# A four-stage network kernel: first scores behind nine stack copies, and a re-ordered joint between linear attention and slots

### Which function is being tuned?

```python
x = x + ga * _L0_attn_ref(h, ...)     # softmax attention
x = x + gb * _L0_ffn_ref(h, ...)      # experts
...
# _L1_attn_ref: linear attention
q2 = q * q; k2 = k * k                # q, k centred
q2 = q2 / (q2.sum(2) + EPS); q2 = _l2norm(q2, -1)
k2 = k2 / (k2.sum(2) + EPS); k2 = _l2norm(k2, -2)
kv = einsum('bnc,bnd->bcd', k2, v)
t2 = einsum('bnc,bcd->bnd', q2, kv) / sqrt(N)
return (v + t2) @ Wln + bln
...
# _L1_ffn_ref: slots
xn = rms_norm(x, gamma_x); se = rms_norm(slot_embeds, gamma_slot)
logits = einsum('bsd,etd->bset', xn, se)
dispatch = softmax(logits, axis=1)
slots = einsum('bsd,bset->betd', xn, dispatch)
processed = gelu(slots @ w1) @ w2
combine = softmax(logits.reshape(b, s, e * t), -1)
out = einsum('bnd,bsn->bsd', processed, combine)
```

### What does the change do?

At the start: attention's steps go by group, pair of blocks and then half of the tokens, so that the first two steps need blocks 0 and 1 alone; nine copies raise `stack`, the other six `stack2`, which TensorE waits for at step 2; for the first batch the copies are dealt anew to SyncE (8) and ScalarE (7). The zeros of `kblk[1]` go from VectorE to GpSimd, in four pieces; `ones_r` is made late in attention; GpSimd multiplies `wo_b` one window earlier. At the joint: the order of the slots' first norm, tokens, logits and maxima against the linear attention's last steps is changed on GpSimd, VectorE, ScalarE and TensorE, the row of `bln` is added in a function of its own, the modulation works in place in `ht`, and in slot window 1 the tokens are transposed behind the sums of the slots.

```diff
-        STEPS = [(g, t, ip) for g in range(HG) for t in range(TB) for ip in range(2)]
+        STEPS = [(g, t, ip) for g in range(HG) for ip in range(2) for t in range(TB)]
-        STACKED = 3 * (HB + 1) * 16
+        STACKED, STACKED2 = 9 * 16, 6 * 16
...
-        COPIES = [("qk_hi", 0, i) for i in (None, *range(HB))] + [("qk_hi", 1, i) for i in (None, *range(HB))] + [("qk_lo", 2, i) for i in (None, *range(HB))]
+        COPIES = [("qk_hi", 0, None), ("qk_hi", 1, None), ("qk_hi", 0, 0), ("qk_hi", 0, 1), ("qk_hi", 1, 0), ("qk_hi", 1, 1), ("qk_lo", 2, 1),
+                  ("qk_lo", 2, None), ("qk_lo", 2, 0), *(("qk_hi", n, i) for n in range(2) for i in (2, 3)), ("qk_lo", 2, 2), ("qk_lo", 2, 3)]
...
+            done = s["stack" if i in (None, 0, 1) else "stack2"]
...
-                    if b == 1:
+                    if b == 0:
                         pool.wait_ge(loads["wo"], 16)
...
+                for i in range(HB):
+                    nc.gpsimd.memset(kblk[1][0:M_ROW, i, :, :].bitcast(F32), 0.0).then_inc(s["blocks"], 1)
                 low(1, 1)
...
                 for name, n, i in COPIES:
-                    if i not in (2, 3):
+                    if i in (None, 0, 2) and (name, i) != ("qk_lo", 0):
                         stack_copy(sp, 0, name, n, i)
...
                     if n == 3:
+                        nc.vector.tensor_copy(T["ones_r"][:, :], T["ones"][:, :]).then_inc(first["ones"], 1)
...
-                nc.vector.memset(kblk[1][0:M_ROW, :, :, :].bitcast(F32), 0.0).then_inc(s["blocks"], 1)
...
-                dve.wait_ge(first["const"], 5)
-                nc.vector.tensor_copy(T["ones_r"][:, :], T["ones"][:, :]).then_inc(first["ones"], 1)
...
                 for name, n, i in COPIES:
-                    if i in (2, 3):
+                    if i in (1, 3) or (name, i) == ("qk_lo", 0):
                         stack_copy(act, 0, name, n, i)
...
+                    if k == 2:
+                        pe.wait_ge(s["stack2"], STACKED2 * (b + 1))
...
+            if q + 1 == STEPS:
+                L.slots.pool_norms(pool, 0)
             pool_queries(pool, q - 1)
-        L.slots.pool_norms(pool, 0)
+        L.slots.pool_next_rstd(pool)
         pool_kernel(pool, STEPS - 1)
-        L.slots.pool_next_rstd(pool)
         pool_queries(pool, STEPS - 1)
...
             vector_kernel(dve, q - 1)
+            if q + 1 == STEPS:
+                L.slots.vector_sums(dve, 0)
+            vector_scaled(dve, q)
             if q + 2 <= STEPS:
                 dve.wait_ge(s["n_h0"], NT * (q + 1))
...
             else:
-                dve.wait_ge(s["ht_ps"], STEPS)
-                L.slots.vector_modulated(dve, 0)
+                L.slots.vector_norms(dve, 0)
+                L.slots.vector_tokens(dve, 0)
                 L.slots.vector_stats(dve, 1)
-            vector_scaled(dve, q)
+            vector_query_sums(dve, q - 1)
+            vector_shifted(dve, q)
             if q + 2 < STEPS:
                 vector_offsets(dve, q + 2)
-            if q + 1 == STEPS:
-                L.slots.vector_sums(dve, 0)
-            vector_query_sums(dve, q - 1)
-            vector_shifted(dve, q)
+            elif q + 2 == STEPS:
+                L.slots.vector_modulated(dve, 0)
+        L.slots.vector_low(dve, 0)
         vector_kernel_norm(dve, STEPS - 1)
-        L.slots.vector_norms(dve, 0)
-        L.slots.vector_tokens(dve, 0)
+        L.slots.vector_modulated(dve, 1)
         vector_kernel(dve, STEPS - 1)
-        L.slots.vector_low(dve, 0)
         vector_output(dve, STEPS - 2)
-        L.slots.vector_modulated(dve, 1)
         L.slots.vector_token_maxima(dve, 0)
+        L.slots.vector_slot_maxima(dve, 0)
         vector_query_sums(dve, STEPS - 1)
-        L.slots.vector_slot_maxima(dve, 0)
         vector_output(dve, STEPS - 1)
...
             if q + 1 < STEPS:
                 scalar_apply(act, q + 1)
+            else:
+                L.slots.scalar_squares(act, 0)
             scalar_keys(act, q)
...
+        if q + 1 == STEPS:
+            L.slots.tensor_tokens(pe, 0)
         for k in range(SB):
             for t in range(TB):
                 last = nc.tensor.matmul(kv_ps[:, k * D:(k + 1) * D], k2[:, TB * k + t, :], ar[:, TB * k + t, :],
...
+            tensor_shift(pe, q)
             tensor_states(pe, q)
-        L.slots.tensor_tokens(pe, 0)
         L.slots.tensor_token_logits(pe, 0, 0)
         L.slots.tensor_token_logits(pe, 0, 1)
+        L.slots.tensor_slot_logits(pe, 0)
         tensor_read(pe, STEPS - 1)
-        L.slots.tensor_slot_logits(pe, 0)
...
-            nc.vector.scalar_tensor_tensor(h0[:, t, :], x, N["mv"][:, t, 0:1], row("scr", b), ALU.subtract, ALU.mult).then_inc(s["h1"], 1)
+            nc.vector.scalar_tensor_tensor(ht[:, t, :], x, N["mv"][:, t, 0:1], row("scr", b), ALU.subtract, ALU.mult).then_inc(s["h1"], 1)
...
-            if fresh:
+            if fresh and tail:
                 tensor_tokens(pe, b, par)
...
+            if fresh and not tail:
+                tensor_tokens(pe, b, par)
```

More of the change, by code:

```diff
@@ L237, in attention @@
         s = sems("a", ["w_" + n for n in LATER] + ["p_" + n for n in FIRST] + [c + "_" + n for c in "bnf" for n in NORM_SEMS] +
-                 ["ht_ps", "ht", "ht_hi", "ht_lo", "v_ps", "v", "qk_ps", "qk_hi", "qk_lo", "stack", "max",
+                 ["ht_ps", "ht", "ht_hi", "ht_lo", "v_ps", "v", "qk_ps", "qk_hi", "qk_lo", "stack", "stack2", "max",
                   "s_ps", "nm_hi", "nm", "mt_ps", "mt", "st_ps", "pt", "pv", "us", "ut_ps", "rec", "o",
@@ L279, in stack_copy @@
             eng.wait_ge(s[name], b + 1)
+            done = s["stack" if i in (None, 0, 1) else "stack2"]
             if i is None:
                 c = (0, 2, 1)[n]
-                eng.dma_start(qs[b % DEEP][c * STACK:(c + 1) * STACK, :, :].bitcast(F32), src[:, 0, :].bitcast(F32)).then_inc(s["stack"], 16)
+                eng.dma_start(qs[b % DEEP][c * STACK:(c + 1) * STACK, :, :].bitcast(F32), src[:, 0, :].bitcast(F32)).then_inc(done, 16)
             else:
@@ L285, in stack_copy @@
                 eng.dma_start(kblk[b % DEEP][r:r + DK, i, :, :].bitcast(F32),
-                              src[i * STACK:(i + 1) * STACK, 1, :].bitcast(F32)).then_inc(s["stack"], 16)
+                              src[i * STACK:(i + 1) * STACK, 1, :].bitcast(F32)).then_inc(done, 16)
         def parts(b, inner):
@@ L366, in window @@
                         if b == 0:
-                            sp.wait_ge(s["blocks"], 1)
+                            sp.wait_ge(s["blocks"], HB)
                         if b == 1:
@@ L417, in low @@
                     need(dve, s["stack"], STACKED * b)
+                    need(dve, s["stack2"], STACKED2 * b)
                     nc.vector.tensor_tensor(qk_lo[:, :, :], qk[:, :, :], qk_hi[:, :, :].bitcast(F32), ALU.subtract).then_inc(s["qk_lo"], 1)
@@ L578, in high @@
                     need(act, s["stack"], STACKED * b)
+                    need(act, s["stack2"], STACKED2 * b)
                     nc.scalar.activation(qk_hi[:, :, :], qk[:, :, :], ACT.Copy).then_inc(s["qk_hi"], 1)
@@ L1504, in scalar @@
                 scalar_front(act, q + 1)
-            else:
-                L.slots.scalar_squares(act, 0)
             scalar_queries(act, q)
@@ L1548, in tensor_keys, with tensor_shift @@
         last.then_inc(s["ka"], 1)
-    def tensor_states(pe, q):
+    def tensor_shift(pe, q):
         pe.wait_ge(s["ar"], q + 1)
@@ L1555, in tensor_states @@
         last.then_inc(s["bln"], 1)
+    def tensor_states(pe, q):
         pe.wait_ge(s["rk2"], q + 1)
@@ L1584, in tensor @@
         tensor_transposed(pe, 1)
+        tensor_shift(pe, 0)
         tensor_states(pe, 0)
@@ L1715, in vector_modulated @@
         for t, x in enumerate(tiles(b)):
-            nc.vector.scalar_tensor_tensor(h0[:, t, :], x, N["mv"][:, t, 0:1], row("scr", b), ALU.subtract, ALU.mult).then_inc(s["h1"], 1)
+            nc.vector.scalar_tensor_tensor(ht[:, t, :], x, N["mv"][:, t, 0:1], row("scr", b), ALU.subtract, ALU.mult).then_inc(s["h1"], 1)
         dve.wait_ge(s["h1"], TB * (b + 1))
         for t in range(TB):
-            nc.vector.scalar_tensor_tensor(ht[:, t, :], h0[:, t, :], N["rstd"][:, t:t + 1], row("shr", b), ALU.mult, ALU.add).then_inc(s["ht"], 1)
+            nc.vector.scalar_tensor_tensor(ht[:, t, :], ht[:, t, :], N["rstd"][:, t:t + 1], row("shr", b), ALU.mult, ALU.add).then_inc(s["ht"], 1)
     def vector_sums(dve, b):
```

### Where does the old version spend its time?

How to read it: one execution, slowest core, us unless ns; L and a number is a source line. 1 busy time by engine, 2 the same in 40 slices (tenths; PEclk the granted TensorE clock), 3 DMA queues, 4 the chain that set the end, 5 groups by cost and what they waited for, 6 DMA issues and landing times. The chain is left out here.

```text
span 552.6 us, 8772 instructions
## 1 busy us (share of the span) xinstructions
PE 491.7 (89%) x2965; PEld 387.5 (70%) x2965; DVE 402.0 (73%) x1061; ACT 307.9 (56%) x511; POOL 168.3 (30%) x182
## 2 busy tenths in 40 slices
PE   4598899999998699988999999999886999999984
PEld 4465666666665467767777778877775888888873
DVE  6878688888877596887787786667865777777621
ACT  2587577777676446555655655456412566655530
POOL 5311222222121544454456465653121011111000
PEclk9999799999999699999999999999957999999989
DMA  3532023122310020000000000000000000000020
GB/s 103 160 103 96 30 73 96 54 78 74 119 51 2 25 77 1 0 1 2 0 1 1 1 1 1 2 0 1 1 1 0 1 2 0 0 1 2 1 68 9
DMA packets 14509, 17.10 MB, mean 31 GB/s; under 512 B 2506, under 2 KB 12420, under 8 KB 14468
## 3 DMA queue, kind: packets, MB, share of 16 engines
q1 hardware_dynamic: 14084, 16.26, 9.4%
q10 hardware_dynamic: 384, 0.33, 0.2%
HBM read 9.22 MB, written 1.07 MB: 19 GB/s over the span
## 5 line engine op out<-in xcount | busy, mean ns | idle before, releaser
L944 POOL TENSOR_TENSOR aw_lo<-aw,aw_hi 128x512 fp32r<-128x512 f32 x68 | 88.9, 1314 | 69.8 <-ACT aw_hi L1110 69.6
L500 DVE TENSOR_REDUCE a_mx<-a_ring 128x2 f32<-128x512 f32 x128 | 85.3, 685 | 24.6 <-PE a_ring L711 24.0
L591 ACT ACTIVATE a_pt<-a_st 128x512 f32<-128x512 f32 x128 | 74.1, 596 | 32.6 <-PE a_st L737 31.0
L1028 DVE TENSOR_TENSOR su<-sg,t_c 128x512 f32<-128x512 f32 x68 | 46.5, 684 | 32.4 <-PE t_c L1178 17.8
L711 PE MATMUL a_ring<-a_kblk,a_qs 96*128 96x512 f32 x128 | 64.0, 506 | 5.7 <-DMA a_kblk<-a_qk_lo 2.6
L1105 ACT ACTIVATE sg<-t_b 128x512 f32<-128x512 f32 x68 | 40.4, 594 | 48.0 <-PE t_b L1178 47.1
L1110 ACT ACTIVATE aw_hi<-aw 128x512 fp32r<-128x512 f32 x68 | 42.5, 627 | 30.1 <-DVE aw L1037 29.3
L737 PE MATMUL a_st<-a_qs,a_kblk 128*128 128x256 f32 x256 | 55.0, 299 | 4.6 <-ACT a_qs L583 2.4
L737 PEld LDWEIGHTS a_st<-a_qs,a_kblk 128*128 128x128 f32 x256 | 47.4, 196 | 16.2 <-ACT a_pt L591 7.3
L1037 DVE TENSOR_TENSOR aw<-su,t_a 128x512 f32<-128x512 f32 x64 | 43.9, 688 | 6.1 <-POOL aw_lo L944 0.5
L711 PEld LDWEIGHTS a_ring<-a_kblk,a_qs 96*128 96x128 f32 x128 | 26.0, 205 | 26.8 <-DVE a_mx L500 15.2
(11 more groups left out here) (294 smaller groups left out, 1169.7 us busy)
## 6 DMA issues: line engine op xcount, KB each, us to landing
a_qs<-a_qk_hi SPq DMA_DIRECT2D x16, 128.0 KB
a_kblk<-a_qk_hi SPq DMA_DIRECT2D x60, 32.0 KB
a_raw<-in_gu_dram SPq DMA_DIRECT2D x2, 576.0 KB, 3.8
a_qs<-a_qk_lo SPq DMA_DIRECT2D x8, 128.0 KB
a_wmod<-in_gu_dram SPq DMA_DIRECT2D x2, 512.0 KB, 3.6
a_kblk<-a_qk_lo SPq DMA_DIRECT2D x30, 32.0 KB
out_dram<-x SPq DMA_DIRECT2D x1, 896.0 KB, 5.7
x<-in_L_attn_q_dram SPq DMA_DIRECT2D x1, 768.0 KB, 4.5
```

Of the source, the lines that this page charges most:

```text
L500: nc.vector.tensor_reduce(mx[:, qt, g, 2 * ip:2 * ip + 2], ring[k % 2][:, :, :], AX.X, ALU.max).then_inc(s["max"], 1)
L591: nc.scalar.activation(pt[:, g % 2, nt, 2 * ip:2 * ip + 2, :], st[k % 2][:, :, :], ACT.Exp, scale=ATTN_SCALE).then_inc(s["pt"], 1)
L944: nc.gpsimd.tensor_tensor(aw_lo[:, n % HL, :], aw[:, n % AW, :], aw_hi[:, n % HL, :].bitcast(F32), ALU.subtract).then_inc(s["aw_lo"], 1)
L1028: nc.vector.tensor_tensor(su[:, n % SU, :], sg[:, n % 2, :], u_ps[n % 2][:, :], ALU.mult).then_inc(s["su"], 1)
```

### How fast was the old version?

| what | value |
|---|---|
| time, median of 3 | 551.53 us |
| the profiled execution's own time | 554.41 us |
| its span | 552.6 us |
| PE busy | 491.7 us (89%) |
| DVE busy | 402.0 us (73%) |
| ACT busy | 307.9 us (56%) |
| POOL busy | 168.3 us (30%) |

### What was predicted before the run?

The prediction took chains between engines, not one full engine, to bound the kernel at attention's start and the joint: 551.5 - 1.7 - 5.3 = 544.5 us, range 540.5 to 548.5.

### Did it help?

New time over old: 0.9846, so faster.

The kernel after takes 544.61 us (median of 4 runs, 543.54 to 545.00); the kernel before, beside it, took 552.12 us (550.55 to 554.21). The ratio on record is 0.9846, with a 95% interval of 0.9814 to 0.9878: 1.5% faster. The profiled execution spans 543.2 us, where that of before spanned 552.6. Of all the runs told of here one, the longest of the kernel with the joint undone (554.71 us), was in a slow state, and its ratio leaves it out.

What follows compares the result with a forecast made beforehand.

Steps and rivals of the forecast that it cites:

- 1.7 us at attention's start: Attention's start: gain counted from ScalarE's fill of the other two block rows ending near 30.0 instead of 31.7 us.
- 5.3 us at the joint: Linear attention to slots: gain counted from first slot logits behind token logits and tokens about 4 us sooner.
- the change acts at two places: Attention's start and the joint: the kernel waits there on chains between engines; 1.7 and 5.3 us counted.
- TensorE's first scores: Attention's start: with nine copies needed instead of fifteen, scores can start near 18.4 us, about 3 us sooner.
- ScalarE's fill of the block rows: Attention's start: fill of the other two ends near 30.0 instead of 31.7 us.
- the first row maxima wait for the fill: Attention's start: first row maxima and all exponentials wait for ScalarE's fill of two stacks, 24.5 to 31.7 us before.
- the slots' first tokens: Joint: tokens come about 4 us sooner, the norm no longer waiting on GpSimd for another power.
- the additions of the negated maxima: Joint: they should come at 411 to 413 us, before at 417.8.
- the reciprocals of the first slots: Joint: VectorE's reciprocals near 419 to 421 us, before at 425.4, since the last linear output must come first.
- this lead lasts to the end: From the joint on: the joint's 5.3 us is subtracted in full from the total time.
- what the forecast named as a possibility: Joint: clock may stay high longer, adding 1 to 2 us, or low stretch moves onto slots' matmuls, taking as much away.

### Why was the prediction right about the time, and only in part about the cause?

The forecast was 544.5 us, from 551.5 less 1.7 us at attention's start and 5.3 us at the joint between linear attention and slots; measured were 544.61 us. That the total is met so closely is luck: a term as large as either of these was left out, and the joint was put too high. By the traces the gain of 9.4 us between the two profiled executions is made up of about 4.4 us from one line that moves a product on GpSimd, 3.5 us from the joint and 1.4 us from the start.

**The main cause was not in the sum.** The forecast said that the change acts at two places, the start and the joint, and that step failed. The largest single part of the gain is that GpSimd's product of `wo_b` moved one window earlier, which the sum gave nothing. In the kernel before, TensorE waited for it at the last step of attention's window 1, for 3.4 us (the chain there: ScalarE and GpSimd make the high and the low part of the next tokens, GpSimd's 2.34 us product follows at 54.3 us, TensorE goes on at 56.7 us), though the first matmul that reads the product comes eleven steps later, at step 10 of window 2. Behind the wait its granted clock was 0.50 from 58 to 62 us. VectorE negates the row maxima twice in each window; from the second negation of window 1 to the first of window 2 the kernel before took 15.2 us and the kernel after 10.1 us. These 5.1 us, less 0.7 us that the early product costs in window 0 (below), are the 4.4. With that one line moved alone the whole kernel took 548.65 us beside 553.45 us, a ratio of 0.9892 (0.9864 to 0.9920), or 6.0 us; with it alone put back in the kernel after, the ratio rose from 0.9846 to 0.9892, or 2.5 us, and the same stretch took 14.4 us. So the whole times put the line between 2.5 and 6.0 us, around what the traces show. With the product left late and only TensorE's wait moved to where the product is read, the stretch took 10.3 us and the kernel 543.74 us beside 552.98 us: so it is TensorE's early wait, and not GpSimd's work or VectorE's, that cost the time.

**The start: right in mechanism and size, not visible in the total.** TensorE's first scores were forecast at 18.4 us and came at 19.2 (they wait for the last of the nine copies to land); ScalarE's fill of the block rows of the key stacks was forecast to end at 30.0 and ended at 30.3, against 31.65 before. The 1.35 us of the fill are what is left of 2.2 us at the scores: with fifteen copies instead of nine the second negation of window 1 came 1.4 us later in two comparisons and 1.8 us in the kernel with the start undone alone, and 1.7 us was forecast. One reading was too wide: the forecast had the first row maxima wait for the fill, but in the kernel before VectorE reduced and negated them from 22.2 to 29.9 us, beside it. What stood behind the fill was ScalarE's copy of the negated maxima (31.68 us before, 30.33 after), and with it the exponentials. The early product then took 0.7 us back by holding VectorE's negation, 2.37 us instead of 0.18; with the product behind the negation those 0.7 us returned. In the measured times the start shows nothing: with it undone alone the ratio was 0.9845 against 0.9846, each with an interval over 0.6% wide. Whether the rest is lost further on or hidden in the spread wasn't settled.

**The joint: right in order, too large in four profiles of five.** Against the entry of the joint (ScalarE's square of the last keys) the slots' first tokens were forecast about 4 us sooner and came 5.0 us sooner, the additions of the negated maxima 5 to 7 and 6.6 us, and the reciprocals of the first slots 4 to 6 and 4.8 us. The step that failed here is that this lead lasts to the end. The clock did what the forecast named as a possibility: it stayed high through the first logits, and was then low from 402 to 419 us, so that the next window's logits ran at half speed, where before they ran at full speed from 425 us on. Windows of the kernel after:

```profile
402.00:404.00 2.00, 2.00 (x10) 2.00 (x11) 2.00 (x3) 0.00 (x0) 0.00 (x0) 0.50 0.00 0
...
416.00:418.00 2.00, 2.00 (x10) 1.90 (x9) 0.81 (x5) 0.02 (x1) 0.89 (x2) 0.50 0.00 0
418.00:420.00 2.00, 2.00 (x12) 1.71 (x12) 1.39 (x2) 1.86 (x2) 0.00 (x0) 0.75 0.00 0
420.00:424.00 4.00, 4.00 (x21) 2.97 (x20) 3.88 (x12) 2.44 (x5) 0.00 (x0) 1.00 0.02 4
```

That gave 1.3 us back and left 3.5. Other profiles bear the clock out as the reason: from the reciprocals to the `proc` matmuls of the next slot window the three kernels with the old order took 8.1 us, four with the new order and the low clock 9.3 to 9.5, and the one with the new order whose clock was full again from 414 us on took 8.1. With the joint undone alone the ratio was 0.9910 against 0.9846, or 3.5 us, give or take 2.7; from the entry to the end the profiles put the joint at 3.5 to 4.1 us in four kernels and at 7.1 us in the one whose clock came back early. A second wait, not forecast, stands ahead of the linear attention's last read: it needs the bank whose values VectorE adds to `x`, and waited 1.97 us for that.

**The sum of the parts.** By the ratios, 6.0 us (the product alone) and 3.5 us (the joint) are already more than the 8.5 us of the whole; with intervals of 1.5 us either way for the one and 2.7 for the other, the parts can't be added more finely than that.

### What carries over to other kernels?

Look for the longest single waits of the engine that sets the pace over the whole trace, also where the diff touches only a line or two: a wait of 3.4 us for a product that was needed eleven steps later was worth about 4 us, more than either of the two places that the change was made for. Put a semaphore wait directly ahead of the instruction that reads the data; then it hardly matters where the producing engine finds the time. A total that agrees with the forecast doesn't show that its terms are right; the start times of the same instruction in both traces do.

### What did the runs show of the hardware?

A GpSimd instruction can hold a small VectorE instruction for its whole length. The first instruction of VectorE's negation, 128x16 with one tensor as input, took 0.18 us alone and 2.37 us beside GpSimd's 2.37 us product of 128x1024, from 36.15 to 38.52 us. The second, with two tensors as inputs, took 2.24 to 2.30 us beside the product in four other kernels (the kernel before, and those with the product late, with TensorE's wait moved and with the joint undone), and 0.17 to 0.18 us with the product out of its way. By the Trainium skill, page "SBUF — State Buffer", section "SBUF: two separate sides", VectorE and GpSimd share one pair of ports as an exclusive lock for the whole instruction, and the later of the two fully blocks; this holds where the VectorE instruction works in a two-port mode, or where it has two inputs in SBUF and the GpSimd instruction reads SBUF. The trace agrees for the instruction with two inputs, at 2.24 to 2.30 us against 0.18; the one with one input was held as long, and in which mode it worked no trace here shows.

A wait of TensorE can cost more than its length. In the kernel before, behind 3.4 us of waiting for the product, TensorE worked at the lower of its two levels (a granted clock of 0.50 is 1.2 GHz) through the 4 us from 58 to 62, with 0.76 and 0.89 in the 4 us on either side; in the kernel with the product put back it was 0.79 from 54 to 58 and 0.79 from 58 to 62. The stretch from the second negation of window 1 to the first of window 2 was 5.1 us longer than in the kernel after in the first and 4.3 us longer in the second. How much of what goes beyond the 3.4 us the clock alone makes wasn't separated. By the Trainium skill, page "TensorE: Matmul & The Clock Gate", Part 1, the clock is set by how busy the engine has been recently; the trace agrees, with 1.33 us busy of the 4 us in which the level fell (54 to 58 us) and 3.78 of the same 4 us in the kernel after, where it stayed high.

The low level at the joint is not the same in each kernel with the same order there. In the kernel after, where it began at 402 us and ended by 419, the joint's entry lies at 390.7 us. With GpSimd's product held behind VectorE's second negation, and the entry at 392.3 us, it came later and left sooner, and the time from the entry to the end was 541.1 - 392.26 = 148.8 us instead of the 151.9 to 152.5 of the other four kernels with the new joint; its windows:

```profile
404.00:406.00 2.00, 1.44 (x12) 1.24 (x12) 2.00 (x5) 0.00 (x0) 0.00 (x0) 1.00 0.00 0
406.00:408.00 2.00, 1.15 (x3) 0.99 (x4) 1.51 (x10) 0.00 (x0) 0.27 (x1) 0.68 0.00 0
408.00:410.00 2.00, 0.90 (x5) 0.60 (x3) 1.12 (x6) 1.92 (x2) 0.74 (x1) 0.50 0.00 0
...
414.00:416.00 2.00, 1.07 (x6) 0.72 (x5) 1.23 (x8) 0.38 (x1) 0.00 (x0) 1.00 0.00 0
```

Against the kernel after, 1.1 of these 3.6 us come by the reciprocals of the first slots, 1.3 from there to the next slot window's `proc` matmuls, and 1.2 behind them. That the clock alone makes them wasn't tried. The profiled execution was the fastest of that kernel's four (542.89 us, granted clock 0.98; the others took 543.67 to 547.55 us at 0.968 to 0.970), so single profiles of one kernel can differ by as much, which is a reason to compare start times of the same instruction ahead of the dip and not only the ends.
